# Last feed-forward layer: each expert over the rows that chose it, in place of all experts over all rows

## The diff under test

The two halves of the rows (eight tiles of 128 rows each) become groups. For each group the kernel ranks the rows inside each expert, gives every expert a whole number of tiles, and scatters each row twice into a list in DRAM by indirect DMA. The list has at most 16 + 7 = 23 tiles, each of one expert, whose number is read into a register of TensorE's queue; the weights are then addressed by that register. Tiles are run in pairs (12 pairs a group, the last with one tile). Results are stored in DRAM, gathered by indirect DMA, weighted and added to the shared expert's result. Six of the eight shared blocks run ahead of the pairs, the seventh at the last pair and the eighth behind it. Layer norm, residual sum and store of all batches stand behind the pairs. The rows of batches 1 and 2 are normalised at the end of the attention phase by VectorE (GpSimd did it in the last layer before), and the weights of gate and up lie side by side.

```diff
+G_TILES = 2 * TPB
+ITEMS = 2 * G_TILES + E1 - 1
+PAIRS = -(-ITEMS // 2)
...
-                dve.wait_ge(x_root, 1)
-                for i in range(TPB):
+                for i in range((BATCH - 1) * TPB):
+                    dve.wait_ge(x_root, i // TPB + 1)
                     nc.vector.tensor_scalar(tile(sub, i), tile(x, i), mean[:, i:i + 1], rstd[:, i:i + 1], ALU.subtract,
                                             ALU.mult).then_inc(y_first, 1)
...
         @block.gpsimd
...
+            def scatter(n):
+
+                g = n // G_TILES
+                pool.wait_ge(put_ready, g + 1)
...
+                for k in range(2):
+                    nc.gpsimd.indirect_dma_start(
+                        out=w["groups"][g][:, :], out_offset=bass.IndirectOffsetOnAxis(ap=put_at[:, k, n:n + 1], axis=0),
+                        in_=sub[:, n, :], in_offset=None, bounds_check=ITEMS * P - 1,
+                        oob_is_err=False).then_inc(scattered[g], 16)
+
+            def fetch(n):
+
+                g = n // G_TILES
+                if n % G_TILES == 0:
+                    for i in range(OUT_BUFS):
+                        pool.wait_ge(stored[i], 16 * (g + 1) * (PAIRS // OUT_BUFS))
+                if n >= DEEP2:
+                    pool.wait_ge(all_sums, n - DEEP2 + 1)
...
+            for n in range(TPB):
+                scatter(n)
+            power(rstd[:, LAST:TILES], l_var[:, 1, :], 2, late_var, late_root)
+            for n in range(TPB, TILES):
+                scatter(n)
+            for n in range(2 * TPB):
+                fetch(n)
+            sum_power(0)
+            sum_power(1)
+            for n in range(2 * TPB, 3 * TPB + 2):
+                fetch(n)
+            sum_power(2)
+            for n in range(3 * TPB + 2, TILES):
+                fetch(n)
+            sum_power(3)
+            sum_power(4)
...
         @block.tensor
...
+            def item_hidden(q):
...
+                pe.wait_ge(x_lo, q + 1)
+                for i, item in enumerate(items):
+                    e = pe.value_load(item_e[g][0:1, item:item + 1], min_val=0, max_val=E1)
+                    experts[q, i] = e
+                    for c in range(KC):
+                        for upper, lower in ((0, 0), (0, 1), (1, 0)):
+                            last = nc.tensor.matmul(ps_gu[q % 2][:, i * D:(i + 1) * D],
+                                                    x_t[lower][:, q % 2, (i * KC + c) * P:(i * KC + c + 1) * P],
+                                                    w_gu[upper][:, c, bass.ds(e, 1), :, :].rearrange("p e k h -> p (e k h)"),
...
+            rank(1)
+            item_rows(0)
+            item_rows(1)
+            item_hidden(0)
+            for q in range(QS):
+                if q + 1 < QS:
+                    item_hidden(q + 1)
+                else:
+                    hidden(BEFORE_ITEMS)
+                item_turned(q)
+                if q + 2 < QS:
+                    item_rows(q + 2)
+                if q > 0:
+                    item_down(q - 1)
+            item_down(QS - 1)
+            hidden(BEFORE_ITEMS + 1)
+            down(BEFORE_ITEMS)
+            down(BEFORE_ITEMS + 1)
...
         @block.vector
...
+            for c in range(KC):
+                y_lower(3, c)
+            choose(3)
+            place(1)
+            x_lower(0)
+            x_lower(1)
+            item_mult(0)
+            for q in range(QS):
+                if q + 1 < QS:
+                    item_mult(q + 1)
+                else:
+                    shared_product(BEFORE_ITEMS)
+                h_lower(q)
+                if q + 2 < QS:
+                    x_lower(q + 2)
+            shared_lower(BEFORE_ITEMS)
+            shared_product(BEFORE_ITEMS + 1)
+            shared_lower(BEFORE_ITEMS + 1)
+            for part in range(2):
+                for n in range(*PARTS_OF_OUT[part]):
+                    combine(n)
+                sum_moments(part)
+            for part in range(2):
+                join(part)
+            for n in range(*PARTS_OF_OUT[2]):
+                combine(n)
+            sum_moments(2)
```

More of the change, by code:

```diff
@@ L2256, in dense_phase @@
-        parts_clear, selects = sem("parts_clear"), sem("selects")
+        scores, sgate = sb("scores", [P, TILES, NE]), sb("sgate", [P, TILES])
+        top, top_at, top_atf = sb("top", [P, TILES, 8]), sb("top_at", [P, TILES, 8], U32), sb("top_atf", [P, TILES, 2])
+        diff, two = sb("diff", [P, 2, TILES]), sb("two", [P, 2, TILES])
+        numbers, steps, item_no = sb("numbers", [P, E1]), sb("steps", [P, E1]), sb("item_no", [P, ITEMS])
+        sums_to = sb("sums_to", [P, 2, E1, E1])
+        before, ones = sb("before", [P, P], BF16), sb("ones", [P, P], BF16)
@@ new lines, in dense_phase @@
+        item_e = [sb(f"item_e{g}", [P, ITEMS], I32) for g in range(2)]
+        gated, product = [[sb(f"{n}{i}", [P, SEQ]) for i in range(2)] for n in ("gated", "product")]
+        h = pair("h", [P, H_BUFS, SEQ])
+        shared_out = sb("shared_out", [P, TILES, D])
+        rows = [sb(f"rows{i}", [P, 2, D]) for i in range(ROW_BUFS)]
+        x_t = pair("x_t", [P, 2, 2 * D])
+        g_rows, h_rows = [[sb(f"{n}{i}", [P, 2, H1]) for i in range(2)] for n in ("g_rows", "h_rows")]
+        h_t = pair("h_t", [P, 2, 2 * P])
@@ L2311, in _ @@
-            sp.wait_ge(stored, 16 * (BATCH + 1))
+            for q in range(ROW_BUFS):
+                load(q)
+            for q in range(QS):
+                if q + ROW_BUFS < QS:
+                    load(q + ROW_BUFS)
+                store(q)
+            for at, end in PARTS_OF_OUT:
+                b, i = divmod(at, TPB)
+                sp.wait_ge(final_rows, end)
+                sp.dma_start(out[b].rearrange("(n p) d -> p n d", p=P)[:, i:i + end - at, :],
+                             x[:, at:end, :]).then_inc(out_stored, 16)
@@ new lines, in sum_power @@
+            def sum_power(n):
+                at, end = PARTS_OF_OUT[n]
+                power(c_inv[:, at:end], c_var[:, at:end], n + 1, sum_var, sum_root)
+            rank_consts()
+            power(l_inv[:, :], l_var[:, 0, :], 1, late_var, late_root)
+            for n in range(HB):
+                down_lower(n)
+            for n in range(TPB):
[3 more added lines that the diff above has]
+                scatter(n)
@@ new lines, in down_upper, with sigmoids @@
+            def down_upper(n):
+                act.wait_ge(down_in, 16)
+                nc.scalar.copy(w_down[0][:, n, :], w_down_raw[:, n, :]).then_inc(down_hi, 1)
+            def sigmoids(g):
+                at = slice(g * G_TILES, (g + 1) * G_TILES)
+                act.wait_ge(diff_ready, 2 * (g + 1))
+                nc.scalar.activation(two[:, :, at], diff[:, :, at], ACT.Sigmoid).then_inc(two_ready, 1)
+                nc.scalar.activation(sgate[:, at], scores[:, at, E1], ACT.Sigmoid).then_inc(two_ready, 1)
@@ new lines, in shared_evac, with x_upper @@
+            def shared_evac(b):
+                act.wait_ge(down_done, 2 * (b + 1))
+                act.wait_ge(two_ready, 2 * (b // 2 + 1))
+                for i in range(TPB):
+                    n = b * TPB + i
+                    nc.scalar.activation(shared_out[:, n, :], ps_d[i // 2][:, i % 2 * D:(i % 2 + 1) * D], ACT.Identity,
+                                         scale=sgate[:, n:n + 1]).then_inc(shared_done, 1)
+            def x_upper(q):
+                act.wait_ge(x_full, q + 1)
+                if q > 1:
+                    act.wait_ge(gu_full, q - 1)
+                wide = len(items_of(q)[1]) * D
+                nc.scalar.copy(x_t[0][:, q % 2, 0:wide], ps_y[q % 2][:, 0:wide]).then_inc(x_hi, 1)
@@ new lines, in made_copy, with finish_rows @@
+            def made_copy(q):
+                act.wait_ge(d_full, q + 1)
+                if q >= OUT_BUFS:
+                    act.wait_ge(stored[q % OUT_BUFS], 16 * (q // OUT_BUFS))
+                n = len(items_of(q)[1])
+                nc.scalar.copy(made[q % OUT_BUFS][:, 0:n, :], ps_d[q % 2][:, 0:n * D].rearrange("p (i d) -> p i d", i=n))\
+                    .then_inc(d_copied, 1)
+            def finish_rows(part):
+                at, end = PARTS_OF_OUT[part]
+                act.wait_ge(offset_ready, part + 1)
+                for n in range(at, end):
+                    act.wait_ge(joined, n + 1)
+                    nc.scalar.activation(x[:, n, :], x[:, n, :], ACT.Identity,
+                                         bias=c_offset[:, n:n + 1]).then_inc(final_rows, 1)
@@ new lines, in _ @@
+            for b in range(2):
+                for c in range(KC):
+                    y_upper(b, c)
+            for n in range(HB):
+                down_upper(n)
+            shared_silu(0)
+            sigmoids(0)
+            shared_silu(1)
+            shared_upper(0)
+            for m in range(2, BEFORE_ITEMS):
+                shared_upper(m - 1)
+                shared_silu(m)
+                if m % 2 == 1:
+                    shared_evac(m // 2 - 1)
+                if m == 3:
```

(232 more changed lines are left out.)

703 lines of the change are left out of this document (265 added, 438 removed).

## The program it belongs to

```python
scores = xf @ gate_w.T                                  # 8 experts
ew, ei = jax.lax.top_k(scores, TOP_K)                   # two of them for each row
ew = jax.nn.softmax(ew, axis=-1)
x1 = jax.nn.silu(jnp.einsum('td,ehd->teh', xf, w_gate)) # w_gate, w_up: 8 x 128 x 256
x3 = jnp.einsum('td,ehd->teh', xf, w_up)
expert_out = jnp.einsum('teh,edh->ted', x1 * x3, w_down)
onehot = jax.nn.one_hot(ei, N_EXPERTS, dtype=ew.dtype)
comb = jnp.einsum('ta,tae->te', ew, onehot)
routed = jnp.einsum('te,ted->td', comb, expert_out)
shared = jax.nn.silu(xf @ sh_gate.T) * (xf @ sh_up.T) @ sh_down.T   # 256 wide, every row
sgate = jax.nn.sigmoid(xf @ se_gate_w.T)
return (routed + sgate * shared).reshape(Bb, Tt, Cc)
# then: x = x + _layernorm(that)
```

## Baseline

| what | value |
|---|---|
| time, median of 3 runs | 980.54 us (978.54 to 980.9) |
| span of the profiled execution | 988.9 us |
| first transposes of the last feed-forward layer | 791.08 us |
| TensorE busy over the whole span | 918.6 us (93%) |
| VectorE, ScalarE, GpSimd busy over the whole span | 609.6, 495.1, 437.1 us |
| TensorE busy from 820 to 840 us, granted clock | 20.00 us of 20, clock 1.00 |
| VectorE, ScalarE, GpSimd busy from 820 to 840 us | 12.30, 9.33, 10.55 us |
| TensorE busy from 982 to 989 us | none |

### One profiled run, no edit

One profiled execution on the slowest core, in us unless ns is written; L12 is line 12 of the kernel. 1 busy time (PEld: TensorE's weight loads), 2 busy tenths in 40 slices (PEclk: granted clock), 3 DMA queues, 4 the chain that ended last, 5 costly groups with the idle time before them and its releaser, 6 DMA issues. The chain is left out here.

```text
span 988.9 us, 17027 instructions
## 1 busy us (share of the span) xinstructions
PE 918.6 (93%) x5652; PEld 724.5 (73%) x5652; DVE 609.6 (62%) x1971; ACT 495.1 (50%) x896; POOL 437.1 (44%) x420
## 2 busy tenths in 40 slices
PE   7899999999769999999997889999999689999997
PEld 5566766765568999999996546576666368888886
DVE  5677798988653444444446777787687246363535
ACT  7266566665223444333444565667677444343332
POOL 5453544436635323223344446455353555535333
PEclk9799999999989999999998997999999999999999
DMA  5443322201224232332213662443421010211201
GB/s 193 153 177 112 124 76 97 75 23 43 84 93 159 104 138 101 132 138 98 83 54 133 216 230 80 165 140 129 155 65 32 1 54 1 97 43 76 85 34 43
DMA packets 52542, 99.83 MB, mean 101 GB/s; under 512 B 7771, under 2 KB 24155, under 8 KB 52342
## 3 DMA queue, kind: packets, MB, share of 16 engines
q1 hardware_dynamic: 49398, 90.54, 26.8%
q0 software_dynamic: 3072, 8.39, 2.6%
HBM read 61.89 MB, written 37.02 MB: 100 GB/s over the span
## 5 line engine op out<-in xcount | busy, mean ns | idle before, releaser
L909 ACT ACTIVATE a_probs<-a_ps_b 128x512 f32<-128x512 f32 x240 | 141.9, 602 | 69.0 <-PE a_ps_b L988 65.3
L543 POOL TENSOR_SCALAR_AFFINE_SELECT a_probs<-a_probs 128x512 f32<-128x512 f32 x128 | 80.5, 645 | 140.5 <-ACT a_probs L909 140.4
L2175 PE MATMUL exp_ps_o<-w_both,exp_h_hi 128*128 128x512 f32 x320 | 116.4, 404 | 0.8 <-DVE exp_out L2079 0.8
L988 PE MATMUL a_ps_b<-a_q_st,a_k_st 104*128 104x256 f32 (+3 forms) x384 | 105.9, 338 | 5.8 <-ACT a_probs L909 3.3
L2042 ACT ACTIVATE exp_h_hi<-shared 128x320 fp32r<-128x320 f32 x128 | 54.0, 438 | 88.8 <-PE shared L2158 88.3
L1280 DVE CUSTOM_DVE_ANT_0 a_masked_s<-a_ps_a,a_mask_f 128x512 f32<-128x512 f32 (+1 forms) x128 | 76.7, 621 | 34.9 <-PE a_ps_a L969 32.2
L1280 DVE CUSTOM_DVE_ANT_0 a_masked_s<-shared,a_mask_f 128x512 f32<-128x512 f32 (+1 forms) x128 | 76.6, 620 | 32.1 <-PE shared L969 30.1
L2094 DVE SCALAR_TENSOR_TENSOR exp_h_lo<-shared,exp_h_hi 128x320 fp32r<-128x320 f32 x128 | 61.2, 490 | 56.7 <-ACT exp_h_hi L2042 53.9
L2336 POOL TENSOR_TENSOR dense_h_lo<-dense_mixed,dense_h_hi 128x512 fp32r<-128x512 f32 x40 | 53.1, 1329 | 96.4 <-ACT dense_h_hi L2401 96.4
L969 PE MATMUL a_ps_a<-a_k_st,a_q_st 96*128 96x512 f32 (+1 forms) x192 | 90.8, 490 | 4.3 <-DVE a_nmax L1280 4.0
L988 PEld LDWEIGHTS a_ps_b<-a_q_st,a_k_st 104*128 104x128 f32 x384 | 72.7, 195 | 28.6 <-ACT a_probs L909 16.0
(11 more groups left out here) (343 smaller groups left out, 2263.1 us busy)
## 6 DMA issues: line engine op xcount, KB each, us to landing
w_raw<-in_m_w SPq DMA_DIRECT2D x16, 1024.0 KB, 5.2
scratch<-a_hi SPq DMA_DIRECT2D x24, 512.0 KB, 3.0
dense_mix_rows<-mix_rows SPq DMA_DIRECT2D x9, 768.0 KB, 6.3
scratch<-a_lo SPq DMA_DIRECT2D x24, 256.0 KB, 2.8
a_q_st<-scratch SPq DMA_DIRECT2D x64, 96.0 KB, 2.2
a_k_st<-scratch SPq DMA_DIRECT2D x64, 96.0 KB, 2.3
exp_rows<-dispatched SPq DMA_DIRECT2D x9, 640.0 KB, 3.9
dispatched<-kept_sub SPq DMA_DIRECT2D x9, 512.0 KB, 2.9
```

Source lines behind the costliest of these rows:

```text
L543: nc.gpsimd.affine_select(out=blocks, in_=blocks, compare_op=ALU.is_ge, fill=0.0, base=0, pattern=[[0, HPG], [1, P]], channel_multiplier=- ...
L909: nc.scalar.activation(probs[:, k, :], ps_b[k % B_BANKS][:, :], ACT.Exp, scale=scale).then_inc(exps, 1)
L988: last = nc.tensor.matmul(ps[:, at:at + wd], k_st[t % STACKS][0:TAIL, h, j * P:(j + 1) * P], q_st[t % STACKS][0:TAIL, h // PER_TILE, j * P ...
L2175: nc.tensor.matmul(bank[:, :], h[0][:, f, rows_at], w2["both"][:, f, :, :].rearrange("p k d -> p (k d)"), start=(f == 0), stop=False, skip ...
```

## Expected

TensorE was taken to bound the old last layer; the new one summed 59 before the pairs + 101 for pairs + 3 last pair + 50 tail = 213 us against 198, so 995 us, range 968 to 1030.

## Measured

Change in run time: +4.4%.

| what | before | after |
|---|---|---|
| time, median | 980.72 us | 1022.58 us (1021.03 to 1025.49) |
| ratio, 95% interval | | 1.0439 [1.0415, 1.0463] |
| span of the profiled execution | 988.9 us | 1021.0 us |
| first transposes of the last layer | 791.08 us | 779.57 us |
| last layer, from these to the end of the span | 197.8 us | 241.4 us |

The kernel became 41.9 us slower. The profiled execution of before was a long one: its span is 8 us above the median of the runs, while the span after lies at the low end of its runs, so a profile does not by itself lengthen the span. It lost that time ahead of the last layer, which it reached 11.5 us later than the execution of after; 9.2 us of these were already lost at the first transposes of the first feed-forward layer (288.79 against 279.64 us).

A forecast was written before the change was run, and what follows sets the result against it.

The forecast's parts named there:

- The direction: Whole kernel: slower than before, by 15 us; chance 0.67 for slower by over 0.3%.
- the register loads: On TensorE's queue in the pairs: no row to price them, not in the sum, only a reason for a range wider upwards.
- TensorE is what bounds the old kernel: Last layer, 791 to 989 us: TensorE bounds it; 32 blocks (134 us) go, 24 pairs (72 us on TensorE alone) come.
- A pair takes 4.2 us, 101 us in all: The 24 pairs: 3.0 us each on TensorE alone, estimated at 4.2 us with the waits between engines, 101 us.
- The estimate of the waits: In each pair: waiting for ScalarE's copy (0.58 us, behind another) and VectorE's subtraction (0.69 us) takes 3.0 us to 4.2.
- The stretch before the first pair, 59 us: Before the pairs: scores, choice, ranking, sixteen scatters of 0.97 us, and VectorE's four choices and second ranking, about 59 us.
- The tail, 50 us and 3 for the last pair: After the pairs: 3 us last pair, then 50 us for combining sixteen tiles, statistics and last sixteen gathers, against 7 before.
- The way to the other side: Pairs overlap to run at TensorE's 3.0 us: 184 us, end about 966 us; chance 0.23 for faster by over 0.3%.

## Review

### Why the prediction was wrong

The direction was right and the size was not: 15 us slower was forecast, 42 us was measured. The last layer was added up to 213 us from a stretch before the pairs, the pairs, and a tail, and took 241.4; 22 us of the 28 missing lie in the pairs, 4 before them and 3 behind. The direction did not hang on the term that was missed (the register loads, below): without it the kernel was still 7 us slower than before (987.35 us).

**The main cause.** The experts' work fell as intended, but it was put into a round of waits through three engines that TensorE goes through 24 times: products, ScalarE's copies of the transposed rows, VectorE's subtraction, a register load, next products. A round takes 5.14 us where TensorE's own work in it is about 3.1 us (1.7 for twelve products, 0.22 and 0.44 for transposes, 0.72 for down, where nothing in the round waits), and the pairs took 122.8 us. With nothing changed but the order, the rows transposed and split one round earlier, a pair took 3.26 us and the kernel 976.47 us, 46.1 us less and 0.4% faster than before. So this round accounts for the whole loss. The largest link of it that the forecast left out is the two register loads: moving only these ahead of the wait gave back 35.2 us (987.35 us).

**TensorE is what bounds the old kernel, and 134 us of its work go while 72 come.** This held: with the rows split earlier the pairs run at 3.26 us, and with the loads moved as well at 3.13, close to the 3.0 that had been worked out for TensorE alone.

**A pair takes 4.2 us, 101 us in all.** This is the step that failed. The late pairs took about 5.1 us, the third to the seventh 6.4, and all 24 together 122.8 us. The mechanism was right: the copy stands behind another one and TensorE waits for the subtraction; without the loads in it that round measured 3.83 us, below the 4.2 that had been estimated. What was mis-sized is a term that the prediction named as a reason for a wider range and set to nothing in the sum, the register loads: 0.89 us of issue before the first products in place of 0.14, and 0.29 us between the two tiles, 1.3 us a pair with what they delay, 31 us in 24 pairs. The estimate of the waits was 0.4 us a pair too high, which by luck hid 9 us of that. The Trainium skill, page "DMA: Bandwidth & Descriptors", section "Latency and other measured facts", gives about 600 ns as the floor of a tensor_load. The 0.75 us more ahead of the first products lies above that floor; whether these register loads are loads of that kind no run here shows. With constants in place of the registers the time was 986.35 us (one run), the same as with the loads moved, so the register addresses themselves cost nothing that can be seen.

**The clock** was not in the sum. From 850 to 880 us, in the first pairs, TensorE had waited for much of the time, its mean granted clock was 0.73 to 0.78, between the levels of 1.2 and 2.4 GHz, and six products took up to 1.65 us in place of 0.99. In a kernel with extra products in the gaps the clock there was 1.00 and the time 1017.14 us, so this is worth about 5 us, if the fillers made the difference. The Trainium skill, page "TensorE: Matmul & The Clock Gate", section "What's actually happening", says that the default state is throttled and that activity releases the throttle; the trace with the extra products agrees, since what was added is activity. It does not settle it, as this clock also differed between kernels whose early pairs are the same.

**The stretch before the first pair, 59 us,** measured 62.9 us. Its clock was 0.78 on average; what it would be at full clock was not tried. In the six other kernels that were run, whose edits touch no more of it than the first pair's register loads, it took 59.4 to 62.2 us, so the estimate was good.

**The tail, 50 us and 3 for the last pair,** measured 55.8 us. The order was as said: the last sixteen gathers stand behind two roots of the layer norm in GpSimd's order, and these wait for VectorE's combining of the first half of the rows. A gather takes 1.30 us from start to start on GpSimd, 1.00 of work and 0.30 of issue, not the 0.97 that had been put in; over fifteen steps that is 5 us. With VectorE combining the first half within the last eight pairs these gathers start at 975.88 us in place of 988.12, and the kernel took 1008.66 us, 13.9 less.

**The way to the other side** was that pairs at TensorE's 3.0 us would end the kernel at about 966 us. The changed kernel did not come to that. With the rows split earlier the pairs overlap well and it took 976.47 us; with the loads moved and the first half combined earlier as well, 961.14 us.

### What to carry to other kernels

When work is cut by gathering it into small items, price the item by its longest round through the engines, not by the engine that had been the bottleneck, and put what the next item needs (turning, splitting, register loads) a round ahead of its wait. A register load was here a delay of the queue and not work: ahead of the wait or behind queued work the products came 0 to 0.3 us later, right after the wait 0.89 us. Count also what becomes serial at both ends; here 63 us before the first pair and 56 us behind the pairs.

### What the runs showed that was not expected

- The same two register loads cost about 1.3 us a pair right after a wait, and left no gap or one of 0.14 to 0.27 us where TensorE still had transposes or products at work.
- The granted clock of identical early pairs differed from run to run: from 850 to 860 us it was 0.76 in the changed kernel and 1.00 in the one whose only edit comes sixteen pairs later, which then had 0.83 from 860 to 900. So a gain of a few microseconds there can't be put down to an edit from one such comparison.
- A gather of 128 rows by indirect DMA costs GpSimd 1.30 us from start to start although each is shown as 1.00 us: sixteen in a row of the first half, whose first and last start at 918.69 and 938.28 us, are 20 us apart, and the last sixteen 21 us (988.12 to 1009.52 us, with a root between them).
